# A mixture of experts on one core: token rows scattered into expert order, instead of a table of slots and gathers

## The chip, the cores and the metric

One core of a Trainium2 chip. The time is device microseconds of one execution of the whole program, from three runs of the kernel before; the profile is of a further execution.

## What is computed

The reference is one transformer layer for 16 sequences of 128 tokens and width 256, in float32: a projection with a low-rank adapter chosen per sequence, causal attention with 16 heads, a residual, a second projection chosen per sequence, and a layer of 16 experts of which each token takes 4. The part that the change touches is the last:

```python
logits = x @ router_weight.T + router_bias
top_val, top_idx = jax.lax.top_k(logits, TOP_K)
top_val = jax.nn.softmax(top_val, axis=-1)
router_scores = zeros.at[arange(T)[:, None], top_idx].set(top_val)
gate_up = einsum('th,ehd->etd', x, gate_up_proj) + gate_up_proj_bias
glu = gate * sigmoid(gate * ALPHA)
out = einsum('etd,edh->eth', (up + 1.0) * glu, down_proj) + down_proj_bias
out = (out * router_scores.T[:, :, None]).sum(axis=0)
```

Here `x` is `x2`, the output of the second projection: 2048 rows of 256 numbers. The kernel computes an expert only for the tokens that chose it: 8192 pairs of token and expert, in tiles of 128 rows, each tile of one expert.

## The kernel before, in words

**Phase one** runs over the 16 sequences ("batches"), in a software pipeline: a step `i` holds attention of batch `i`, projections of batch `i + 1` and the tail (output projection, `x2`, router) of batch `i - 1`; the placing of tokens of batch `i - 2` is in it too. Every engine has its own list of work, with semaphores between them; loops of two steps repeat it. VectorE's `place` (L882) turns the rank of a token within its expert into a slot number, 16 x 2048 slots in all, and makes for each of a token's four experts a pair of row number and gate (`pair`). GpSimd's `scatter` (L378) writes the pairs into `slot_table` in DRAM, four indirect DMAs of 128 pairs per batch. In the same queue of GpSimd stand `residual` (L362, which makes `xb`; VectorE's `x1_out` reads it) and `mask_k` (L369). SP stores `x2` to `x2_rows` (L302) and loads the experts' weights, one expert per step (L305, L307).

**Between the phases** VectorE counts tiles per expert and makes a plan, the expert of each tile and the table column it begins at (L955 to L966). SP loads the table (L342), TensorE picks the columns that are used by a matmul (L644), VectorE makes `row_of` and `weight_of` of them (L978, L980). TensorE runs filler matmuls, `keep_busy` (L432), meanwhile.

**Phase two** runs over `NT` = 79 tiles (64 full ones at least, the rest for experts whose last tile is not full). Per tile: GpSimd gathers 128 rows of `x2_rows` by `row_of` (L407); TensorE transposes them (L655), ScalarE copies them out (L772), TensorE multiplies by gate and up weights (L662), VectorE and ScalarE compute the gated unit (L990 to L1010 and L781), TensorE transposes it (L670) and multiplies by the down weights (L677), VectorE adds the bias and the gate (L1000) into `yb`, and GpSimd adds the 128 rows into `out` for even tiles, into `more_rows` for odd ones (L414, an indirect DMA that accumulates). An add waits for the add before it into the same tensor. There are four buffers `xg`, two `yb`, and two of most others. On TensorE a step of tile `t` is: transposition of tile `t + 1`, down product of tile `t - 3`, transposition back of `t - 2`, gate-up product of `t`. The loops are of four tiles; at the start of each, `experts` (L244) reads eight numbers of the plan into registers of the engine.

At the end SP loads `out` and `more_rows` in four parts, VectorE adds them (L1017), SP stores.

Of the kernel before, what the change touches and what calls it, by code (L numbers as in the profile page):

```python
# [29 lines left out]
RT = ROWS // 128  # L30
# [3 lines left out]
TK = TCOLS // 128  # L34
NTP = 80
EMPTY = float(ROWS + 2 * S)
# [7 lines left out]
def adaln_attn_moe(nc: bass.Bass, a, out):  # L44

    ctx = ExitStack()
    with ctx:
# [13 lines left out]
        table_flat = slot_table.rearrange("(q s) two -> q (s two)", q=128)  # L61
        table_by_col = slot_table.rearrange("(k c p) two -> c k (p two)", k=TK, c=128)

        small = sb("small", [128, 128 + 2 * E + CH + 2 * C + C * E + 2])
# [14 lines left out]
        pad_row = part(1)  # L81
# [36 lines left out]
        x2 = [sb(f"x2_{i}", [S, H]) for i in range(2)]  # L118
# [11 lines left out]
        pairs = sb("pairs", [S, 2 * TOPK * 2])  # L130
        pair = [pairs[:, i * 2 * TOPK:(i + 1) * 2 * TOPK].rearrange("p (j two) -> p j two", two=2) for i in range(2)]
# [7 lines left out]
        table = kM[:].rearrange("p c h t -> p (c h t)")[:, 0:TK * 256].rearrange("c (k p two) -> c k p two", k=TK, two=2)  # L139
# [13 lines left out]
        plan = P[0:1, 0].rearrange("p h s -> p (h s)").bitcast(I32)[:, 0:2 * S]  # L153
        pick = P[:, 1].rearrange("p h s -> p (h s)")[:, 0:TK * NTP].rearrange("p (k t) -> p k t", k=TK)
        zeros = hT[:].rearrange("p c t -> p (c t)").bitcast(BF16)

        def halves(t):
# [3 lines left out]
        xg = halves(WvT) + halves(WT)  # L161
# [5 lines left out]
        yb = halves(WqT)  # L167
        row_of = halves(WkT)[0][:, 0:NTP].bitcast(I32)
        weight_of = halves(WkT)[1][:, 0:NTP]
# [23 lines left out]
        s_tinit = sem("table_init_stored")  # L193
# [5 lines left out]
                 "pair_done selsum_done").split()  # L199
        z = {n: sem(n) for n in names}  # L200
        s_x1_stored = [sem(f"x1_stored{i}") for i in range(2)]
        s_x2_stored = [sem(f"x2_stored{i}") for i in range(2)]
        s_scattered = [sem(f"pairs_scattered{i}") for i in range(2)]
# [5 lines left out]
        s_table = sem("table_loaded")  # L209
        s_tableT = sem("tiles_picked")  # L210
        s_index = sem("indices_done")
        s_gathered = [sem(f"rows_gathered{i}") for i in range(4)]
# [31 lines left out]
        def experts(eng, engine, k):  # L244

            _, v = nc.values_load_multi_w_load_instructions(
                plan[0:1, bass.ds(k * 4, 8)], engines=(engine,), min_val=0, max_val=E - 1,
                skip_runtime_bounds_check_because="the plan keeps its numbers in this range")
            return v

        def tile_steps(eng, engine, full, hi, body):


            def four(k):
                v = experts(eng, engine, k)
                for u in range(4):
                    if not isinstance(k, int) or 4 * k + u < hi:
                        body(k * 4 + u, u, k, lambda back, u=u: v[PLAN_AT + u - back])
            four(0)
            with eng.Fori(0, full - 1) as j:  # L260
                four(j + 1)
            for k in range(full, (hi + 3) // 4):
                four(k)
# [9 lines left out]
        def _(sp):  # L273
# [43 lines left out]
            sp.dma_start(pairs[:], a["pairs"]).then_inc(s_rest, 16)  # L317
            late(0, 0, 0)

            sp.dma_start(table_flat, a["table"]).then_inc(s_tinit, 16)  # L320
            sp.wait_ge(s_init, 2)
            sp.dma_start(x2_rows[ROWS:ROWS + PADROWS], zrow[:]).then_inc(s_pad, 16)
# [16 lines left out]

            for par in range(2):  # L340
                sp.wait_ge(s_scattered[par], 16 * TOPK * (B // 2))
            sp.dma_start(table.rearrange("c k p two -> c k (p two)"), table_by_col).then_inc(s_table, 16)  # L342
# [14 lines left out]
        def _(pool):  # L357
# [4 lines left out]
            def residual(b, par, half):  # L362
                wait(pool, s_late[par], (half + 1) * 48)
                if isinstance(b, int) and b == 0:
                    pool.wait_ge(s_pad, 48)
# [12 lines left out]
            def scatter(b, bp):  # L378
                stand_alone(pool, (z["slotrow_done"], b + 1), (z["pair_done"], b + 1))
                if isinstance(b, int) and b == 0:  # L380
                    pool.wait_ge(s_tinit, 16)
# [16 lines left out]
            pool.wait_ge(s_index, 2)  # L398
            for par in range(2):
                pool.wait_ge(s_x2_stored[par], 16 * (B // 2))  # L400
                pool.wait_ge(s_x1_stored[par], 16 * (B // 2))
            pool.wait_ge(s_pad, 48)

            def gather(t):

                stand_alone(pool, (f["xgT_ready"], t - 3))
                pool.indirect_dma_start(  # L407
                    out=xg[t % 4][:], out_offset=None, in_=x2_rows,
                    in_offset=bass.IndirectOffsetOnAxis(ap=row_of[:, t:t + 1], axis=0)).then_inc(s_gathered[t % 4], 16)

            def add(t):
# [3 lines left out]
                    out=(out, more_rows)[t % ACCS], out_offset=bass.IndirectOffsetOnAxis(ap=row_of[:, t:t + 1], axis=0),  # L415
                    in_=yb[t % 2][:], in_offset=None, compute_op=ALU.add).then_inc(s_added[t % ACCS], 16)

            for t in range(4):
                gather(t)
            for t in range(NT + 3):  # L420
                if t + 4 < NT:
                    gather(t + 4)
                if t >= 3:
                    add(t - 3)
# [3 lines left out]
        def _(pe):  # L428
# [120 lines left out]
            def step(i, par, half):  # L549
# [18 lines left out]
                if isinstance(i, int) and i == 1:  # L568
                    pe.wait_ge(s_rest, 32)
# [65 lines left out]
            pe.matmul(M[0][0:1, 0:128], tile_of[:, 0:1], ident[:], start=True, stop=True)  # L635
            pe.matmul(M[0][:, 128:256], tile_of[:, 1:2].broadcast_to([128, 128]), ident[:], start=True, stop=True)\
                .then_inc(s_planrow, 1)
            keep_busy(30, onesb, causal)

            pe.wait_ge(s_plan, PLAN)  # L640
            pe.wait_ge(s_table, 16)
            for w in range(2):
                for k in range(TK):
                    m = pe.matmul(M[1][:, w * 128:w * 128 + NTP], table[:, k, :, w], pick[:, k, :],  # L644
                                  start=(k == 0), stop=(k == TK - 1))
            m.then_inc(s_tableT, 1)
# [4 lines left out]
            def xt(t, par, four, turn):  # L651
                wait(pe, s_gathered[four], (turn + 1) * 16)
                wait(pe, f["xgT_done"], t - 1)
                for c in range(C):
                    m = pe.transpose(XTB[par][:, c * 128:(c + 1) * 128], xg[four][:, c * 128:(c + 1) * 128], ident[:])  # L655
# [25 lines left out]
            def tstep(t, u, k, expert):  # L681
                par = u % 2
                if within(t, 1, NT):
                    xt(t + 1, 1 - par, (u + 1) % 4, k + (u + 1) // 4)
# [408 lines left out]
```

## Time and profile before

| | |
|---|---|
| median of 3 runs | 596.63 us (595.83 to 597.23) |
| profiled execution | 599.94 us |
| its span | 598.1 us |
| TensorE busy | 551.8 us (92%) |
| VectorE busy | 375.6 us (63%) |
| GpSimd busy | 343.5 us (57%) |
| ScalarE busy | 243.1 us (41%) |
| chain of waits that ended last | TensorE 55%, DMA 12%, issue 11%, GpSimd 10% |

Busy shares are means over phases with different limits. The span is split by time: phase one ends at about 293 us, the tiles begin with the first gate-up product at 312.11 us and the sums at the end start at 576.39 us.

### The profile page before, as it was taken

To read this page: it belongs to the slowest core of one execution; us is meant where nothing else is said; L and a number is where in the kernel's file an instruction comes from. 1 tells how busy PE (TensorE), PEld (TensorE's weight loads), DVE (VectorE), ACT (ScalarE), POOL (GpSimd) and SP (SyncE) were. 2 spreads that over 40 slices of the span, in tenths; PEclk is the share of its full clock that TensorE was granted. 3 is DMA by queue.
4 is the path that set the end of the run, shared out by engine and by line. 5 is a ranking of instruction groups with operands and counts; after the bars stand their busy time and mean duration, and the time that the engine had idled before them with its cause. 6 is when DMAs were issued, how large, how long until landed. Compare 5 with 4: busy or idle time off the path is not lost.

```text
span 598.1 us, 11572 instructions
## 1 busy us (share of the span) xinstructions
PE 551.8 (92%) x2870; PEld 377.2 (63%) x2871; DVE 375.6 (63%) x1077; ACT 243.1 (41%) x705; POOL 343.5 (57%) x275
## 2 busy tenths in 40 slices
PE   8999999999999999999889999999999999999800
PEld 4787777888877778887445655555555655556400
DVE  0546666555566665557408877777787777777712
ACT  2565555556655555565103333323333332333200
POOL 2321455554444555444536887888888888888520
PEclk9999999999999999999999999999999999999965
DMA  6933765654555544432013445454554545455468
GB/s 198 315 111 124 134 139 133 98 124 125 124 121 140 143 134 116 123 92 94 19 54 70 76 82 79 79 84 77 85 78 79 79 79 86 75 86 78 55 146 302
DMA packets 48904, 66.32 MB, mean 111 GB/s; under 512 B 9731, under 2 KB 39427, under 8 KB 48867
## 3 DMA queue, kind: packets, MB, share of 16 engines
q1 hardware_dynamic: 31666, 45.29, 28.3%
q0 software_dynamic: 17216, 20.79, 22.0%
q8 instruction: 8, 0.13, 0.1%
q14 instruction: 14, 0.11, 0.1%
HBM read 46.85 MB, written 19.46 MB: 111 GB/s over the span
## 4 chain that ended last, share of the span: by engine, by line
PE 55%; DMA 12%; issue 11%; POOL 10%; DVE 6%; DVEq 2%; SPq 2%; ACT 1%; POOLq 0%; ACTq 0%
PE bank L545 9%; PE bank L531 9%; DMA more_rows<-WqT,WkT 7%; PE bank L662 5%; PE bank L515 5%; PE bank L538 5%; POOL out_rows L414 4%; PE bank L508 3%; PE bank L456 3%; PE bank L677 2%; POOL more_rows L414 2%; PE bank L470 2%; PE bank L522 2%; PE bank L509 2%; POOL WvT L407 2%
## 5 line engine op out<-in xcount | busy, mean ns | idle before, releaser
L662 PE MATMUL bank<-We,PT 128*128 x316 | 150.1, 597 | 0.0
L374 POOL TENSOR_TENSOR kM<-kT,small 128x1024 f32<-128x1024 f32 x32 | 60.0, 1897 | 135.3 <-ACT kT L725 124.5
L677 PE MATMUL bank<-We,PT 128*128 x316 | 83.2, 386 | 11.1 <-ACT PT L785 10.9
L712 ACT ACTIVATE P<-P,nmax 128x128 f32<-128x128 f32 x256 | 82.7, 393 | 6.1 <-DVE nmax L812 5.5
L383 POOL DMA_INDIRECT slot_table<-pairs,slot_row x64 | 62.7, 979 | 28.2 <-issue 21.8
L662 PEld LDWEIGHTS bank<-We,PT 128*128 128x128 f32 x316 | 53.8, 190 | 39.0 <-issue 37.9
L414 POOL DMA_INDIRECT out_rows<-WqT,WkT x40 | 64.0, 1601 | 17.2 <-issue 11.5
L781 ACT ACTIVATE W<-P 128x256 f32<-128x256 f32 x79 | 32.9, 416 | 100.7 <-DVE P L993 100.7
L414 POOL DMA_INDIRECT more_rows<-WqT,WkT x39 | 62.0, 1591 | 16.4 <-issue 13.3
L990 DVE TENSOR_TENSOR P<-bank,be 128x512 f32<-128x512 f32 x79 | 54.1, 685 | 27.6 <-issue 16.8
L545 PEld LDWEIGHTS bank<-vaug,PT 128*128 128x128 f32 x512 | 62.2, 192 | 11.4 <-ACT PT L719 11.3
L677 PEld LDWEIGHTS bank<-We,PT 128*128 128x128 f32 x316 | 53.8, 190 | 20.7 <-issue 16.6
L772 ACT ACTIVATE PT<-bank 128x256 f32<-128x256 f32 x79 | 30.3, 383 | 89.4 <-PE bank L655 89.2
L531 PE MATMUL bank<-kM,qT 128*128 128x512 f32 x128 | 66.5, 603 | 0.0
L545 PE MATMUL bank<-vaug,PT 128*128 128x17 f32 x512 | 64.8, 259 | 0.5 <-ACT PT L719 0.5
L1000 DVE SCALAR_TENSOR_TENSOR WqT<-be,WkT,bank 128x256 f32<-128x256 f32 x79 | 37.6, 476 | 32.2 <-DMA more_rows<-WqT,WkT 18.1
L719 ACT ACTIVATE PT<-bank 128x512 f32<-128x512 f32 x64 | 38.2, 597 | 44.1 <-PE bank L538 43.3
L407 POOL DMA_INDIRECT WvT<-x_rows,WkT x40 | 41.0, 1025 | 20.4 <-DVE WkT L980 8.5
L407 POOL DMA_INDIRECT WT<-x_rows,WkT x39 | 41.5, 1065 | 12.3 <-issue 10.1
L812 DVE TENSOR_REDUCE nmax<-P 128x4 f32<-128x512 f32 x64 | 43.5, 679 | 1.2
L807 DVE TENSOR_TENSOR P<-bank,patterns 128x512 f32<-128x512 f32 x64 | 43.4, 678 | 1.3 <-PE bank L531 1.3
L538 PE MATMUL bank<-small,P 128*128 128x128 f32 x256 | 39.0, 275 | 0.0
(115 smaller groups left out, 817.1 us busy)
## 6 DMA issues: line engine op xcount, KB each, us to landing
We<-in_experts SPq DMA_DIRECT2D x16, 768.0 KB, 6.3
be<-in_expert_biases SPq DMA_DIRECT2D x16, 384.0 KB, 9.2
W<-in_W SPq DMA_DIRECT2D x16, 256.0 KB
more_rows<-xb SPq DMA_DIRECT2D x1, 2176.0 KB, 9.6
xT<-in_xT SPq DMA_DIRECT2D x16, 128.0 KB
xrow<-in_x SPq DMA_DIRECT2D x16, 128.0 KB
b<-in_b SPq DMA_DIRECT2D x16, 128.0 KB
out_rows<-x SPq DMA_DIRECT2D x16, 128.0 KB, 5.2
```

The costliest lines, as they stand in the source:

```text
L374: pool.tensor_tensor(out=kM[:, c], in0=kT[:, c, :].unsqueeze(1).broadcast_to([128, CH, S]), in1=kmask[:].unsqueeze(2).broadcast_to([128, C ...
L383: pool.indirect_dma_start(out=slot_table, out_offset=bass.IndirectOffsetOnAxis(ap=slot_row[bp][:, j:j + 1], axis=0), in_=pair[bp][:, j, :] ...
L407: pool.indirect_dma_start(out=xg[t % 4][:], out_offset=None, in_=x2_rows, in_offset=bass.IndirectOffsetOnAxis(ap=row_of[:, t:t + 1], axis= ...
L414: pool.indirect_dma_start(out=(out, more_rows)[t % ACCS], out_offset=bass.IndirectOffsetOnAxis(ap=row_of[:, t:t + 1], axis=0), in_=yb[t % ...
L531: pe.matmul(SC[g][:], qT[:, c, :], kM[:, c, n:n + GH, :].rearrange("p e t -> p (e t)"), start=True, stop=True).then_inc(z["scores_ready"], 1)
L538: m = pe.transpose(PB[g % 2][:, n * S:(n + 1) * S], P[:, g, n, :], ident[:])
L545: m = pe.matmul(PB[g % 2][:, n * (HD + 1):(n + 1) * (HD + 1)], PT[g % 2][:, n, :], vaug[par][:, g * GH + n, :], start=True, stop=True)
L662: m = pe.matmul(GU[par][:], xgT[par][:, c * 128:(c + 1) * 128], We[:, bass.ds(e * WE + c * 2 * D, 2 * D)], start=(c == 0), stop=(c == C - 1))
L677: m = pe.matmul(YB[par][:, 0:H], hhT[par][:, c * 128:(c + 1) * 128], We[:, bass.ds(e * WE + (C * 2 * D + c * H), H)], start=(c == 0), stop ...
L712: m = act.activation(P[:, g, n, :], P[:, g, n, :], ACT.Exp, bias=nmax[:, g, n:n + 1])
L812: dve.tensor_reduce(out=nmax[:, g], in_=P[:, g], axis=AX.X, op=ALU.max, negate=True).then_inc(z["max_done"], 1)
L990: dve.tensor_tensor(out=g2, in0=GU[par][:], in1=be[:, bass.ds(expert(0) * BE, 2 * D)], op=ALU.add)\
```

## The change

- `x2` gets 17 more columns: the token's number (as an integer) and 16 gates, one for each expert, zero where it isn't chosen. VectorE's `place` writes them.
- GpSimd scatters these rows of 273 numbers to `x_sorted` in DRAM, in expert order, four indirect DMAs of 128 rows per batch, instead of the pairs. Each expert has room for 17 x 128 rows.
- SP's store of `x2`, the table, its filling, its load, the picking and `row_of` and `weight_of` go.
- Behind the last row of each expert a tile of 128 pad rows is written (`pad_behind`): eight by SP, eight by ScalarE's queue, from DRAM to DRAM.
- A tile is loaded by a plain DMA from SP, a ring of eight buffers; the loads begin when all scatters and pads have landed. The add takes its row numbers from the tile's own column, the gate too is a column of the tile.
- There are four `yb` buffers, and the loops of phase two are of eight tiles, with twelve numbers read at each start on TensorE and VectorE, eight on SP.
- Between the phases TensorE runs 20 filler matmuls after the plan, not 30 and then 20.

The core of the diff:

```diff
-        x2_rows = nc.dram_tensor("x2_rows", [ROWS + PADROWS, H], F32, kind="Internal").ap()
-        slot_table = nc.dram_tensor("slot_table", [128 * TCOLS, 2], F32, kind="Internal").ap()
+        x_sorted = nc.dram_tensor("x_sorted", [TCOLS * 128, XW], F32, kind="Internal").ap()
+        x_tiles = x_sorted.rearrange("(t p) w -> t p w", p=128)
...
-        xg = halves(WvT) + halves(WT)
+        xg = [kMf[:, i * XW:(i + 1) * XW] for i in range(RING - 1)] + [WkT[:].rearrange("p c n -> p (c n)")[:, 0:XW]]
-        yb = halves(WqT)
+        yb = halves(WqT) + halves(WoT)
...
+        def pad_behind(eng, engine, lo, hi):
+            eng.wait_ge(s_first_pad, 1)
+            _, v = nc.values_load_multi_w_load_instructions(
+                first_pad[0:1, lo:hi], engines=(engine,), min_val=0, max_val=TCOLS * 128 - 128,
...
+            for i in range(hi - lo):
+                eng.dma_start(x_sorted[bass.ds(v[i], 128)], a["pad_tile"]).then_inc(s_pads, 16)
...
-                wait(sp, z["x2_done"], b + 1)
-                sp.dma_start(x2_rows[bass.ds(b * S, S)], x2[par][:]).then_inc(s_x2_stored[par], 16)
...
+            pad_behind(sp, mybir.EngineType.SP, 0, E // 2)
+            sp.wait_ge(s_plan, PLAN)
             for par in range(2):
                 sp.wait_ge(s_scattered[par], 16 * TOPK * (B // 2))
-            sp.dma_start(table.rearrange("c k p two -> c k (p two)"), table_by_col).then_inc(s_table, 16)
+            sp.wait_ge(s_pads, 16 * E)
+            def load(k):
+                v = planned(mybir.EngineType.SP, 1, k, 0, RING, TCOLS - 1)
+                for u in range(RING):
+                    if not isinstance(k, int) or RING * k + u < NT:
+                        wait(sp, s_added[u % 2], k * (RING // 2 * 16) + (u // 2 - 3) * 16)
+                        sp.dma_start(xg[u], x_tiles[bass.ds(v[u], 1)].rearrange("o p w -> (o p) w")).then_inc(s_loaded[u], 16)
...
             def scatter(b, bp):
-                stand_alone(pool, (z["slotrow_done"], b + 1), (z["pair_done"], b + 1))
+                stand_alone(pool, (z["slotrow_done"], b + 1), (z["token_done"], b + 1), (z["gate_done"], b + 1))
                 for j in range(TOPK):
                     pool.indirect_dma_start(
-                        out=slot_table, out_offset=bass.IndirectOffsetOnAxis(ap=slot_row[bp][:, j:j + 1], axis=0),
-                        in_=pair[bp][:, j, :], in_offset=None).then_inc(s_scattered[bp], 16)
+                        out=x_sorted, out_offset=bass.IndirectOffsetOnAxis(ap=slot_row[bp][:, j:j + 1], axis=0),
+                        in_=x2[bp][:], in_offset=None).then_inc(s_scattered[bp], 16)
...
-            def gather(t):
-                stand_alone(pool, (f["xgT_ready"], t - 3))
-                pool.indirect_dma_start(
-                    out=xg[t % 4][:], out_offset=None, in_=x2_rows,
-                    in_offset=bass.IndirectOffsetOnAxis(ap=row_of[:, t:t + 1], axis=0)).then_inc(s_gathered[t % 4], 16)
...
-                wait(dve, s_x2_stored[par], half * 16)
+                wait(dve, s_scattered[par], half * (16 * TOPK))
...
-                    wait(dve, s_added[par], k * 32 + (u // 2 * 16 - 32) + 16)
+                    wait(dve, s_added[par], k * (RING // 2 * 16) + (u // 2 - 2) * 16)
```

GpSimd's list at the start of phase two is the place of the main term. Before, gathers (L407) and adds (L414) stand in turn; `xgT_ready` counts transpositions, `yb_done` finished tiles, `rows_added0` and `rows_added1` landed adds.

```order
L407 DMA WvT<-x_rows,WkT 128x256
L407 DMA WT<-x_rows,WkT 128x256 x2
L407 DMA WvT<-x_rows,WkT 128x256 [waits xgT_ready] x2
L407 DMA WT<-x_rows,WkT 128x256 [waits xgT_ready] x2
L414 DMA out_rows<-WqT,WkT 2176x256 [waits yb_done]
L407 DMA WvT<-x_rows,WkT 128x256 [waits xgT_ready]
L414 DMA more_rows<-WqT,WkT 2176x256 [waits yb_done]
```

And now, behind the last scatters (L392):

```order
L392 DMA x_sorted<-x_1,slot_row 34816x273 x3
L414 DMA out_rows<-WqT,kM 2176x256 [waits yb_done,pad_rows_stored,x1_stored0,x1_stored1]
L414 DMA more_rows<-WqT,kM 2176x256 [waits yb_done]
L414 DMA out_rows<-WoT,kM 2176x256 [waits yb_done,rows_added0]
L414 DMA more_rows<-WoT,kM 2176x256 [waits yb_done,rows_added1]
```

The gathers are gone from this queue, and the adds alternate between two halves of `WqT` and two of `WoT`.

SP's list between the phases is the second place. Before, it waits for the scatters and loads the table into `kM` (L342), and its next work is the sums at the end (L349):

```order
L300 DMA out_rows<-x_1 128x256 [waits x1_done]
L302 DMA x_rows<-x_1 128x256 [waits x2_done]
L342 DMA kM<-slot_table 128x2x256 [waits pairs_scattered1,pairs_scattered0]
L349 DMA We<-out_rows 128x4x256 [waits rows_added1,rows_added0]
L349 DMA We<-more_rows 128x4x256
```

Now (the last of eight pads, then the first loads of tiles; TENSOR_LOAD reads numbers into registers):

```order
L264 ISA
L264 DMA x_sorted<-in_pad_tile 16x2184
L238 TENSOR_LOAD P [waits rows_scattered1,pad_rows_behind_experts_stored,rows_scattered0,plan_steps]
L349 ISA
L349 DMA kM<-x_sorted 128x273
```

The wait for the scatters is joined by one for the pads, and a read of registers stands between that wait and the first load.

VectorE's `place` of the last batch, ahead of the plan, is the third. Before:

```order
L885 TENSOR_TENSOR prod<-onehot,rank 128x64 [waits rank_done]
L888 TENSOR_REDUCE esum<-etop 128x1 [waits etop_done]
L892 TENSOR_REDUCE slot_row<-prod 128x4 [waits pairs_scattered1,prod_done]
L894 RECIPROCAL einv<-esum 128x1 [waits esum_done]
L895 TENSOR_SCALAR pairs<-pairs 128x4
L898 TENSOR_SCALAR pairs<-etop,einv 128x4 [waits einv_done]
L955 TENSOR_SCALAR cnt<-bank 128x16 [waits counts_ready]
```

Now:

```order
L873 TENSOR_TENSOR prod<-onehot,rank 128x64 [waits gsum_done,rank_done]
L876 TENSOR_REDUCE esum<-etop 128x1 [waits etop_done]
L879 TENSOR_REDUCE slot_row<-prod 128x4 [waits prod_done]
L881 RECIPROCAL einv<-esum 128x1 [waits esum_done]
L882 CAST x_1<-small 128x1
L884 TENSOR_TENSOR prod<-onehot,etop 128x64 [waits slotrow_done]
L887 TENSOR_REDUCE gate<-prod 128x16 [waits prod_done]
L891 TENSOR_SCALAR x_1<-gate,einv 128x16 [waits gsum_done,einv_done]
L946 TENSOR_TENSOR P<-bank,small 1x16 [waits counts_ready]
L947 TENSOR_SCALAR cnt<-bank 128x16
```

The two operations on `pairs` are replaced by four, and one that makes the pads' addresses (L946) comes ahead of the plan.

## Rows read from the trace of the kernel before

**Rows 1.** Table by stage: stretch and its length, busy time, clock, DMA share, GB/s.
```profile
98.00:201.00 103.00, 103.00 (x676) 81.77 (x676) 63.77 (x218) 58.69 (x174) 50.40 (x43) 1.00 0.54 125
345.00:440.00 95.00, 90.36 (x351) 54.60 (x350) 73.14 (x175) 30.36 (x88) 77.10 (x59) 1.00 0.50 81
```
**Rows 2.** Groups of GpSimd in phase two: busy us, mean ns | idle before.
```profile
L414 POOL DMA_INDIRECT out_rows<-WqT,WkT x40 | 64.0, 1601 | 17.2 <-issue 11.5 <-DVE WqT L1000 5.4 <-PE bank L655 0.3
...
L414 POOL DMA_INDIRECT more_rows<-WqT,WkT x39 | 62.0, 1591 | 16.4 <-issue 13.3 <-DVE WqT L1000 2.8 <-PE bank L655 0.3
...
L407 POOL DMA_INDIRECT WT<-x_rows,WkT x39 | 41.5, 1065 | 12.3 <-issue 10.1 <-PE bank L655 1.5 <-DVE WqT L1000 0.6
L407 POOL DMA_INDIRECT WvT<-x_rows,WkT x40 | 41.0, 1025 | 20.4 <-DVE WkT L980 8.5 <-issue 5.5 <-DVE WqT L1000 4.9
```
**Rows 3.** Order of time, gate-up products of tiles 0, 3, 10 and 78.
```profile
312.11 1.88 PE L662 MATMUL bank<-We,PT 128*128 x4
...
319.98 1.88 PE L662 MATMUL bank<-We,PT 128*128 x4
...
341.13 1.88 PE L662 MATMUL bank<-We,PT 128*128 x4
...
562.32 1.88 PE L662 MATMUL bank<-We,PT 128*128 x4
```
**Rows 4.** Who waited for whom: total us, times, longest.
```profile
DVE WqT L1000 <- DMA more_rows<-WqT,WkT: 18.1, 26, 1.8
```
**Rows 5.** The line of the adds (L414), from issue to landing.
```profile
DMA to landing us min/median/max: 3.5/3.8/4.1
```
**Rows 6.** Order of time and chain (middle two rows) between the phases.
```profile
293.45 0.23 DVE L898 TENSOR_SCALAR pairs<-etop,einv 128x4 f32<-128x4 f32 x1
...
298.27 3.73 DMA slot_table<-pairs,slot_row
302.06 2.92 DMA kM<-slot_table
...
306.09 4.48 PE L432 MATMUL bank<-patterns 128*128 128x512 bf16 x20
```
**Rows 7.** Waits at loop edges, and one edge in order of time.
```profile
DVE P L990 <- issue: 16.8, 17, 1.1
...
337.73 0.69 DVE L990 TENSOR_TENSOR P<-bank,be 128x512 f32<-128x512 f32 x1 [1.08 <-PE bank L662]
...
340.19 0.42 DVE L1010 SCALAR_TENSOR_TENSOR W<-P,W 128x256 f32<-128x256 f32 x1
...
340.92 0.38 PE L670 MATMUL bank<-small,W 128*128 128x128 f32 x2
```
**Rows 8.** Phase one in order of time, with idle time before in brackets.
```profile
151.87 0.73 POOL L367 TENSOR_TENSOR xb<-xrow,biases 128x256 f32<-128x256 f32 x1
...
154.07 0.40 DVE L833 TENSOR_TENSOR x<-bank,xb 128x256 f32<-128x256 f32 x1
...
158.42 0.18 DVE L821 RECIPROCAL rsum<-bank 128x4 f32<-128x4 f32 x1 [1.21 <-PE bank L545]
...
168.01 0.97 POOL L383 DMA_INDIRECT slot_table<-pairs,slot_row  x1 [0.30 <-issue]
...
178.00 0.42 DVE L840 TENSOR_TENSOR x<-bank,b 128x256 f32<-128x256 f32 x1 [2.01 <-PE bank L470]
```
**Rows 9.** DMA issues: count, KB each, median us from issue to landing.
```profile
be<-in_expert_biases SPq DMA_DIRECT2D x16, 384.0 KB, 9.2
...
more_rows<-xb SPq DMA_DIRECT2D x1, 2176.0 KB, 9.6
```
**Rows 10.** TensorE's clock at the end (by stage), and the first fillers.
```profile
572.00:573.00 1.00, 0.00 (x0) 0.00 (x0) 0.00 (x0) 0.00 (x0) 0.46 (x1) 0.50 0.56 48
...
1.18 4.40 PE L432 MATMUL bank<-hT 128*128 128x512 bf16 x11 [1.18 <-DVE hT L794]
```
**Rows 11.** The last write of `yb`, in order of time.
```profile
571.23 0.48 DVE L1000 SCALAR_TENSOR_TENSOR WqT<-be,WkT,bank 128x256 f32<-128x256 f32 x1 [1.64 <-DMA out_rows<-WqT,WkT]
```

More of the change, by code:

```diff
@@ L80, in adaln_attn_moe @@
         tile_id = part(1)
-        pad_row = part(1)
+        token_of = part(B)
         patterns = sb("patterns", [128, (GH + 2) * 128], BF16)
@@ L117, in adaln_attn_moe @@
         x1T = sb("x1T", [128, C, S])
-        x2 = [sb(f"x2_{i}", [S, H]) for i in range(2)]
+        x2 = [sb(f"x2_{i}", [S, XW]) for i in range(2)]
         x2T = sb("x2T", [128, C, S])
@@ L129, in adaln_attn_moe @@
         slot_row = [sb(f"slot_row{i}", [S, TOPK], I32) for i in range(2)]
-        pairs = sb("pairs", [S, 2 * TOPK * 2])
-        pair = [pairs[:, i * 2 * TOPK:(i + 1) * 2 * TOPK].rearrange("p (j two) -> p j two", two=2) for i in range(2)]
+        gate = sb("gate", [S, E])
         dtop = sb("dtop", [S, TOPK])
@@ L208, in adaln_attn_moe @@
         s_planrow = sem("plan_on_one_row")
[L209 to L212, printed above, removed]
+        s_first_pad = sem("first_pad_rows_known")
+        s_pads = sem("pad_rows_behind_experts_stored")
+        s_loaded = [sem(f"tile_loaded{i}") for i in range(RING)]
         s_added = [sem(f"rows_added{i}") for i in range(ACCS)]
@@ L251, in tile_steps, with eight @@
         def tile_steps(eng, engine, full, hi, body):
[L254 to L259, printed above, removed]
-            with eng.Fori(0, full - 1) as j:
-                four(j + 1)
-            for k in range(full, (hi + 3) // 4):
-                four(k)
+            def eight(k):
+                v = planned(engine, 0, k, PLAN_AT, PLAN_AT + RING, E - 1)
+                for u in range(RING):
+                    if not isinstance(k, int) or RING * k + u < hi:
+                        body(k * RING + u, u, k, lambda back, u=u: v[PLAN_AT + u - back])
+            eight(0)
+            with eng.Fori(0, full - 1) as j:
+                eight(j + 1)
+            for k in range(full, (hi + RING - 1) // RING):
+                eight(k)
+        def pad_behind(eng, engine, lo, hi):
+            eng.wait_ge(s_first_pad, 1)
+            _, v = nc.values_load_multi_w_load_instructions(
+                first_pad[0:1, lo:hi], engines=(engine,), min_val=0, max_val=TCOLS * 128 - 128,
+                skip_runtime_bounds_check_because="a count is at most the rows kept for an expert less 128")
+            for i in range(hi - lo):
+                eng.dma_start(x_sorted[bass.ds(v[i], 128)], a["pad_tile"]).then_inc(s_pads, 16)
         def within(t, off, n=B):
@@ L414, in add @@
                 pool.indirect_dma_start(
[L415 to L424, printed above, removed]
+                    out=(out, more_rows)[t % ACCS], out_offset=bass.IndirectOffsetOnAxis(ap=xg[t % RING][:, H:H + 1].bitcast(I32), axis=0),
+                    in_=yb[t % 4][:], in_offset=None, compute_op=ALU.add).then_inc(s_added[t % ACCS], 16)
+            for t in range(NT):
+                add(t)
         @block.tensor
@@ L634, in _, with xt @@
             pe.wait_ge(s_plan, PLAN_TILES)
[L635 to L641, printed above, removed]
             for w in range(2):
[L643 to L646, printed above, removed]
+                m = pe.matmul(M[0][0:1, w * 128:(w + 1) * 128], tile_of[:, w:w + 1], ident[:], start=True, stop=True)
+            m.then_inc(s_planrow, 1)
             keep_busy(20, onesb, causal)
             pe.wait_ge(s_experts, 16 * 2 * E)
-            def xt(t, par, four, turn):
-                wait(pe, s_gathered[four], (turn + 1) * 16)
+            def xt(t, par, slot, turn):
+                wait(pe, s_loaded[slot], (turn + 1) * 16)
                 wait(pe, f["xgT_done"], t - 1)
                 for c in range(C):
-                    m = pe.transpose(XTB[par][:, c * 128:(c + 1) * 128], xg[four][:, c * 128:(c + 1) * 128], ident[:])
+                    m = pe.transpose(XTB[par][:, c * 128:(c + 1) * 128], xg[slot][:, c * 128:(c + 1) * 128], ident[:])
                 m.then_inc(f["xgT_ready"], 1)
@@ L884, in place @@
                 wait(dve, z["rank_done"], b + 1)
+                wait(dve, z["gsum_done"], b)
                 dve.tensor_tensor(out=prod[:], in0=onehot[:], in1=rank[:].unsqueeze(1).broadcast_to([S, TOPK, E]),
```

111 lines of the change are left out of this document (50 added, 61 removed).

## The prediction

> **What bounds the kernel now.** I read the table by stage first, then the groups of the stage with the smallest TensorE share, then the order of time there. In phase one (98 to 201 us) TensorE is busy 103.00 of 103 us; in phase two (345 to 440) only 90.36 of 95, at full clock, while GpSimd is busy 77.10 [rows 1]. So phase one is TensorE's, and phase two is not quite. The groups say why: per tile GpSimd issues one gather, mean 1025 or 1065 ns, and one add, mean 1601 or 1591 ns, each behind a gap of about 0.30 us (12.3 in 39 for the one gather) [rows 2]: 1.05 + 1.60 + 0.60 = 3.25 us a tile. TensorE's gate-up products show both paces: tile 3 starts at 319.98 and tile 10 at 341.13, 21.15 us for 7 tiles, 3.02 each, while GpSimd's backlog is not yet felt; tile 78 starts at 562.32, so tiles 3 to 78 take 242.34 us, 3.23 each [rows 3]. That is GpSimd's 3.25. The way from GpSimd to TensorE is VectorE: it waits 18.1 us in 26 waits for the adds into `more_rows`, because `yb` has two buffers [rows 4].
>
> **Phase two, the main term.** The 79 gathers leave GpSimd. What stays there is 1.60 + 0.30 = 1.90 us a tile, below TensorE's 3.02, and four `yb` buffers let VectorE run four tiles ahead of the adds instead of two. Late next is TensorE itself: its matmuls, weights and tile count don't change. The pace goes from 3.23 to 3.02 over 75 tiles: 242.34 - 75 x 3.02 = **-15.8 us**. The loads now go through SP's queue: 139,776 bytes a tile instead of 131,072, issued when the add of eight tiles before has landed. That tile's `yb` is written while VectorE works on tile t-6, and tile t is transposed ahead of the product of tile t-1: some ten microseconds at 3.02 a tile, in which an add (3.5 to 4.1 us [rows 5]) and a load (the table's 256 KB took 2.92 [rows 6]) fit with about 3 to spare. Nothing else is queued on SP then.
>
> **Loop edges.** Every four tiles VectorE now stands 1 us still while its sequencer reads eight expert numbers: 16.8 us in 17 waits [rows 7]. TensorE bears that: at 337.73 VectorE begins a tile after such an edge and ends it at 340.61, and TensorE takes the result at 340.92 [rows 7], 0.31 us to spare. After the change the edge comes every eight tiles with twelve numbers. By count it is 1.0 x 12 / 8 = 1.5 us, 0.5 more than now and 0.2 beyond the spare. The bound below is 0 (the slow VectorE instruction after the edge, which ran beside a GpSimd add, may be fast again), the bound above 0.5 at nine edges. I take 0.1 each: **+1.0 us**.
> The Trainium skill, "Runtime: NRT & Kernel Launch", section "Instruction fetch mechanics", gives about 200 ns per register for such a load even in bulk. By that the twelve cost 2.4 us; the row's eight in about 1.0 are nearer 125 ns, so the trace speaks against it, though part of a load may be hidden in the row.
>
> **Phase one.** GpSimd's 64 scatters now move rows of 1092 bytes instead of pairs of 8. Their price isn't in the trace: below stands the scatter of pairs at 0.97 [rows 8] and the gathers of 1024-byte rows at 1025 to 1065; above, the adds of 1024-byte rows at 1.60 [rows 2]. The gather is nearest (same rows, no arithmetic), so 1.0, that is nothing. Cover: behind the four scatters GpSimd computes `xb` (ends 152.60), and VectorE first uses it at 154.07, 1.47 us later [rows 8]. VectorE gets three more small operations per batch and loses one; by their like (0.22 for the product, 0.26 for the reduction, and gaps) +0.6 us, hidden where it idles 1.21 us for TensorE right behind them [rows 8]. New is a wait: `x2` may be overwritten only when the scatters of two batches before have landed. Now the last of four is issued at 168.01 and `x2` is written at 178.00 [rows 8], 10 us later, against 3.73 for landing pairs [rows 6]; four scatters of 140 KB may take twice that and stay hidden. Removed are SP's store of `x2` and the filling of the table: neither is waited for. Sum 0.
>
> **Between the phases.** Today the last scatter has landed at 302.06; then come the table (2.92), picking, gather, and the first product at 312.11: 10.05 us [rows 3, 6]. Now the pads decide. VectorE ends batch 15 at 293.68 today [rows 6]; +0.6, then the first-pad sum, and SP and ACT each read eight addresses (1.0 by the edge's row) and issue from about 295.8. Sixteen pads are 2.24 MB, and the nearest row is the zero fill of 2176 KB, 9.6 us to landing [rows 9]: 305.4. The last scatters share the engines: 0.56 MB more at that rate, 2.4 us, at most 307.8. I take 306.6. Then SP reads eight tile numbers (1.0), issues two loads (0.6), the second lands (2.9, as the table's 256 KB did), transposition and copy take about 0.4 each with TensorE on both tiles: 311.9, **-0.2 us**. Bounds: pads hidden behind the scatters (-3.5) and pads at half that rate (+9).
> The Trainium skill, "DMA: Bandwidth & Descriptors", section "Specifications", gives a fabric ceiling of 435 GB/s. By it the pads take 5.1 us as an estimate and the sum is some 4 us lower; the row is 232 GB/s, wait and issue included, and I keep the row.
>
> **TensorE's clock.** Thirty filler matmuls and the picking go; twenty fillers (4.48 us [rows 6]) end near 302, and then TensorE idles 7 to 9 us, where today it has short gaps. At the end of phase two, with no product left, the granted clock is 0.50 by 572 [rows 10]: 1.2 instead of 2.4 GHz. I expect that here. The price is in the first row of the kernel: 11 fillers took 4.40 us at the start [rows 10], 20 took 4.48 later, 0.40 against 0.22 each, so 2 us lost until it is back: **+2.0 us** (0 if the grant holds, 4 if it comes back late).
>
> **The end.** VectorE's last `yb` at 571.23 waited 1.64 us for an add two tiles back [rows 11]; with four buffers it does not: **-1.6 us**. The sums behind it are the same.
>
> **Sum.** -15.8 + 1.0 - 0.2 + 2.0 - 1.6 = -14.6 us. The profiled execution took 599.94, so 585.3; it stands 3.31 above the median of 596.63, so against the median **582.0 us**.
>
> **Rivals.**
> 1. *Scatters at the add's price.* 1.60 instead of 0.98 makes the four 2.5 us longer; 1.0 of it outlasts the cover before VectorE uses `xb`, and with the 0.6 of new work VectorE is 0.4 to 1.0 late at what TensorE waits for, in 14 batches: 6 to 14 us on 582, about 592. For it: the add is also an indirect write of whole rows to memory. Against: the gathers.
> 2. *Register reads set the loop.* If the twelve reads cost twice the eight (the two old edges in one), VectorE is 0.7 us too late at nine edges: +6, about 587. For it: the 0.31 us of spare. Against: a read of many numbers has a fixed part. It is the page's rule above at work.
> 3. *GpSimd was not the pace.* If VectorE holds phase two at 3.23 by itself (its six operations and the edge come to nearly 3 us), the main term is nil: about 597, no change. Against: tiles 3 to 10 ran at 3.02 with the same VectorE work and an edge in it.
> 4. *Slower: `x2` waits for its scatters.* Place: VectorE's wait ahead of the `x2` sum, with everything of TensorE behind it. While the scatters move, SP has 1.1 MB of expert weights in the same engines; those biases take 9.2 us to land [rows 9]. Up to 10 us from the last scatter's issue is hidden; each microsecond more costs 14. The gain is eaten from 11 us on; at 12 it is 582 + 28 = 610. For it: 8.9 MB more in phase one at a DMA share already at 0.54 [rows 1]. Against: that share leaves nearly half, and pairs land in 3.73.
>
> **How the numbers follow.** Forecast 0.67, rival 1 0.10, rival 2 0.08, rival 3 0.05, rival 4 0.07; 0.03 is left for the good ends together (pads hidden, grant kept, no edge): about 575. The range runs from 575, over the forecast's own 577 to 587 and rival 2, to 590, the near half of rival 1. What a measurement can tell from no change is about 0.2%, 1.2 us. Faster: forecast, good ends, rivals 1 and 2, 0.88; same: rival 3, 0.05; slower: rival 4, 0.07.
>
> **What would show it.** Right: gate-up products 3.02 us apart to the end, VectorE's waits for adds gone, GpSimd busy about 1.6 us a tile, phase one still TensorE's without a gap, the first product near 312 with pads as its releaser, TensorE's clock at half for some microseconds there. Wrong: scatters well above 1 us, VectorE's `x2` sum waiting for a DMA, TensorE waiting for a loaded tile, or edges after which TensorE stands still.

## The result, and the profile after

The changed kernel takes **582.73 us** (median of 4 runs, 582.10 to 583.86); the kernel before takes 596.93 on the same chip (595.83 to 597.31). The ratio is 0.9767, 95% interval 0.9746 to 0.9788: 14.2 us less, where 14.6 were forecast (582.0, range 575 to 590). The profiled executions differ by 17.9 us of span (598.1 and 580.2): that of before stood 3.0 us above its median (599.94 against 596.93), that of after 0.6 below.

The table by stage for phase two and the groups of GpSimd (busy us, mean ns | idle before), as in [rows 1, 2]:

```profile
345.00:440.00 95.00, 95.00 (x376) 58.33 (x375) 78.89 (x190) 33.95 (x95) 50.19 (x31) 1.00 0.52 90
```
```profile
L392 POOL DMA_INDIRECT x_sorted<-x,slot_row x64 | 62.9, 982 | 28.8 <-issue 16.6 <-DVE x L891 12.2
...
L414 POOL DMA_INDIRECT out_rows<-WoT,kM x20 | 33.2, 1660 | 35.0 <-DVE WoT L982 32.1 <-issue 2.3 <-DMA out_rows<-WqT,kM 0.7
...
L414 POOL DMA_INDIRECT more_rows<-WqT,kM x20 | 31.2, 1562 | 25.5 <-DVE WqT L982 23.0 <-issue 2.5
```

TensorE has no gap left where it was busy 90.36 of 95 us, GpSimd went from 77.10 to 50.19 and now waits for VectorE's `yb`. The first line on GpSimd answers a term of phase one: a scatter of 128 rows of 1092 bytes holds its queue for 982 ns, one of pairs of 8 bytes 0.97 us [rows 8].

TensorE's gate-up products of tiles 0 to 3 and 78, answering to [rows 3]:

```profile
311.66 2.86 PE L648 MATMUL bank<-We,PT 128*128 x4
...
314.58 1.88 PE L648 MATMUL bank<-We,PT 128*128 x4
...
317.57 1.91 PE L648 MATMUL bank<-We,PT 128*128 x4
...
320.62 1.88 PE L648 MATMUL bank<-We,PT 128*128 x4
...
547.24 1.88 PE L648 MATMUL bank<-We,PT 128*128 x4
```

From tile 3 to 78 it is now 226.62 us instead of 242.34, 3.02 a tile to the end. These rows split the 17.9 us of span: up to the first product -0.45, from it to tile 3 +1.09 (8.96 instead of 7.87; the first product takes 2.86 us), tiles 3 to 78 -15.72, behind tile 78 -2.8.

The last write of `yb`, answering to [rows 11]:

```profile
554.47 0.48 DVE L982 SCALAR_TENSOR_TENSOR WoT<-be,kM,bank 128x256 f32<-128x256 f32 x1 [1.55 <-PE bank L663]
```

Between the phases, the chain's two longest pieces (start, us) and what SP's queue waited for (total us, times, longest):

```profile
300.76 6.37 DMA x_sorted<-in_pad_tile
307.92 2.03 DMA kM<-x_sorted
```
```profile
SPq L341 <- DMA x_sorted<-x,slot_row: 5.2, 1, 5.2
SPq L342 <- DMA x_sorted<-in_pad_tile: 0.6, 1, 0.6
```

The chain names the pads, which landed at 307.13. SP's waits add what the chain hides: the last scatters had landed only 0.6 us before. The last of them was issued at 299.05, so it took some 7.5 us to land, where pairs took 3.73 [rows 6].

### The profile page after: what moved, and what is told of

The parts are those of the page before. It is cut to its first block, busy times and chain, and to the rows that moved or that the text cites. A ratio compares the mean times of both kernels' runs of the same rounds, so it can differ in the third digit from the quotient of the medians.

```text
span 580.2 us, 11586 instructions
## 1 busy us (share of the span) xinstructions
PE 539.3 (93%) x2832; PEld 374.4 (65%) x2833; DVE 381.8 (66%) x1106; ACT 244.5 (42%) x705; POOL 262.3 (45%) x196
## 4 chain that ended last, share of the span: by engine, by line
PE 90%; DMA 3%; SPq 2%; DVE 2%; issue 1%; POOL 0%; ACT 0%; DVEq 0%; POOLq 0%; ACTq 0%
PE bank L648 23%; PE bank L663 11%; PE bank L540 9%; PE bank L526 9%; PE bank L510 5%; PE bank L533 5%; PE bank L641 3%; PE bank L503 3%; PE bank L656 3%; PE bank L451 3%; PE bank L465 2%; PE bank L517 2%; PE bank L427 2%; PE bank L504 2%; PE bank L493 2%; DMA We<-more_rows 1%
## 5 line engine op out<-in xcount | busy, mean ns | idle before, releaser
L392 POOL DMA_INDIRECT x_sorted<-x,slot_row x64 | 62.9, 982 | 28.8 <-issue 16.6
L414 POOL DMA_INDIRECT out_rows<-WqT,kM x20 | 32.9, 1647 | 48.1 <-DVE WqT L982 45.8
L414 POOL DMA_INDIRECT out_rows<-WoT,kM x20 | 33.2, 1660 | 35.0 <-DVE WoT L982 32.1
L641 PEld LDWEIGHTS bank<-small,kM 128*128 128x128 f32 x140 | 19.8, 143 | 45.3 <-issue 44.5
L414 POOL DMA_INDIRECT more_rows<-WqT,kM x20 | 31.2, 1562 | 25.5 <-DVE WqT L982 23.0
L987 DVE SCALAR_TENSOR_TENSOR W<-W,kM,P 128x256 f32<-128x256 f32 x70 | 33.9, 485 | 5.5 <-ACT W L768 2.4
```

Source lines behind the costliest of these rows:

```text
L392: pool.indirect_dma_start(out=x_sorted, out_offset=bass.IndirectOffsetOnAxis(ap=slot_row[bp][:, j:j + 1], axis=0), in_=x2[bp][:], in_offse ...
L414: pool.indirect_dma_start(out=(out, more_rows)[t % ACCS], out_offset=bass.IndirectOffsetOnAxis(ap=xg[t % RING][:, H:H + 1].bitcast(I32), a ...
```

## Experiments

Ratios are to the kernel before, run beside each; it took 598.38 to 599.28 us on these chips. The changed kernel, run again on one of them, is the yardstick.

| kernel | us | ratio, 95% interval |
|---|---|---|
| changed, again | 584.41 | 0.9750 (0.9736 to 0.9763) |
| changed, two `yb` | 585.06 | 0.9774 (0.9757 to 0.9791) |
| before, four `yb` | 592.85 | 0.9903 (0.9885 to 0.9920) |
| changed, gathers back | 598.60 | 1.0008 (0.9991 to 1.0026) |
| changed, 54 fillers | 581.73 | 0.9719 (0.9703 to 0.9735) |
| full tiles first | 582.74 | 0.9724 (0.9710 to 0.9737) |
| late pads | 578.00 | 0.9643 (0.9629 to 0.9658) |
| late pads, 40 + 4 fillers | 578.80 | 0.9664 (0.9647 to 0.9680) |
| late pads, awaited late | 576.38 | 0.9616 (0.9597 to 0.9634) |
| pads from SBUF | 586.33 | 0.9777 (0.9759 to 0.9796) |
| numbers read twice, one set unused | 584.37 | 0.9741 (0.9721 to 0.9761) |
| numbers read twice, both used | 613.50 | 1.0264 (1.0236 to 1.0291) |

The yardstick:

> The changed kernel itself, unaltered, as the yardstick of this call and for the earlier experiments, whose chip ran the kernel before at 598.38 us instead of 596.93. Expected 0.977 of the kernel before: 582 to 585 us, by every theory.

584.41 us, 0.9750 of the kernel before: by these ratios the others are compared.

### What made phase two faster: the gathers or the buffers

Two buffers in the changed kernel:

```
-yb = halves(WqT) + halves(WoT)
+yb = halves(WqT)
-in_=yb[t % 4][:]
+in_=yb[t % 2][:]
-wait(dve, s_added[par], k * 64 + (u // 2 - 2) * 16)
+wait(dve, s_added[par], k * 64 + (u // 2 - 1) * 16)
```


> The changed kernel with two yb buffers instead of four, so that VectorE again waits for the add of two tiles before; no gather comes back. Theory (the gathers in GpSimd's queue set the 3.23 us of a tile before, the buffers only carried it to VectorE): gate-up products stay 3.02 us apart, VectorE waits little for adds except at the end, where the wait of about 1.6 us comes back: 583 to 585 us. Rival (the two buffers were the cause): 3.2 us a tile again, 14 to 16 us more, about 597 us.

Four buffers in the kernel before (the same lines the other way):

> The kernel before with four yb buffers instead of two, gathers and index table as they were. Theory (GpSimd's queue is the pace): 3.25 us of gather and add a tile stay, products stay 3.23 apart, VectorE's waits for adds shrink but TensorE then waits for the gathered rows; only the last wait at the end goes: 594 to 597 us. Rival (the buffers were the cause): 3.02 us a tile and about 582 us.

Gathers back in the changed kernel, into buffers that nobody reads:

```
+def gather(t):
+    stand_alone(pool, (f["xgT_ready"], t - 3), (s_spare[t % 2], t // 2 * 16))
+    pool.indirect_dma_start(out=spare[t % 2], out_offset=None, in_=x_rows,
+        in_offset=IndirectOffsetOnAxis(ap=x2[t % 2][:, H:H + 1].bitcast(I32), axis=0))
-for t in range(NT):
-    add(t)
+for t in range(4):
+    gather(t)
+for t in range(NT + 3):
+    if t + 4 < NT: gather(t + 4)
+    if t >= 3: add(t - 3)
```


> The changed kernel with one indirect gather of 128 rows of 1024 bytes a tile put back into GpSimd's queue, in the old order between the adds, into two spare buffers that nobody reads. Theory (the queue time of the gathers was the cost, not the rows that they bring): GpSimd is back at 3.25 to 3.3 us a tile, products move to 3.2 to 3.3 apart, 597 to 602 us. Rival (what counted was waiting for the gathered rows or the index table): 3.02 us a tile, about 583 us.

The same stretch of the table in the three kernels, in this order:

```profile
345.00:440.00 95.00, 95.00 (x379) 58.64 (x378) 79.05 (x190) 33.54 (x95) 50.75 (x32) 1.00 0.55 90
```
```profile
345.00:440.00 95.00, 94.98 (x366) 55.84 (x365) 78.39 (x183) 32.73 (x91) 77.01 (x60) 1.00 0.50 80
```
```profile
345.00:440.00 95.00, 93.64 (x362) 55.16 (x362) 76.76 (x180) 32.64 (x90) 77.02 (x60) 1.00 0.62 125
```

GpSimd's busy time stands ahead of the last three columns: 50.75, 77.01, 77.02 us. Where the gathers are in its queue it is at 77, whoever reads what they bring, and tiles 3 to 78 take 3.15 and 3.21 us each (319.30 to 555.25, and 321.69 to 562.31); where they are not, 3.02 (321.17 to 548.01 with two buffers). At 77 the queue is full: with some 60 gaps of 0.3 us it fills the 95. The gathers back cost the whole gain: 598.60 against 598.38. So the queue time was the cost, and the rival of that run falls. Nor is it the traffic of the gathers: the loads of tiles land in 2.2 us with them and in 2.3 without (medians of 330 to 560 us).

How the queue reaches TensorE differs. In the kernel before it goes by VectorE, which waits for landed adds [rows 4]. With four buffers and in the third kernel TensorE's weight loads wait for rows, once gathered, once loaded by SP, whose loads wait for adds (one row of each; total us, times, longest):

```profile
PEld bank L655 <- DMA WvT<-x_rows,WkT: 21.0, 28, 0.9
```
```profile
PEld bank L656 <- DMA kM<-x_sorted: 41.3, 51, 1.9
```

The third kernel is 5.7 us of span slower than the second: 2.4 by tile 3, since its transition is the changed kernel's, and 4.7 from tile 3 to 78, less 1.4 at the end. Why its pace is 3.21 and not 3.15 isn't settled.

The buffers alone were expected to be worth 4 us at most and gave 5.5. With two, GpSimd and VectorE held each other up: GpSimd's adds waited for `yb` 8.2 us in all, 3.5 of them once at the start [rows 2], and a `yb` for the add of two tiles before. With four the adds start 3.14 us apart (320.78 to 565.98, 78 steps) instead of 3.22. From tile 3 to 78 the buffers alone take off 6.4 us, the change with two buffers 15.5. Once the gathers are gone two buffers do nearly as well (1.4 us by the ratios, whose intervals overlap).

### Loop edges

The changed kernel's sequencers read twelve numbers at an edge; the rows of the reads, first of before (eight numbers), then of after:

```profile
L246 DVEq TENSOR_LOAD <-P x21: 599/800/915, 306.9 to 569.1; - x21
L246 PEldq TENSOR_LOAD <-P x21: 587/592/783, 310.6 to 564.9; - x21
```
```profile
L238 DVEq TENSOR_LOAD <-P x11: 846/851/1401, 298.0 to 552.5; - x11
L238 PEldq TENSOR_LOAD <-P x11: 846/852/1033, 310.1 to 549.1; - x11
```

A first attempt at doubling the read did not double it:

```
+if engine == DVE:
+    planned(engine, 0, k, PLAN_AT, PLAN_AT + RING, E - 1)
 v = planned(engine, 0, k, PLAN_AT, PLAN_AT + RING, E - 1)
```


> The changed kernel in which VectorE and its sequencer read the twelve expert numbers twice at each of the ten edges; the second copy is the one used. Theory (with four yb buffers and GpSimd out of the way VectorE has half a microsecond of idle time in each tile, so that an edge is hidden): at most 0.2 us for each edge, 584 to 586 us where the changed kernel takes 584.4. Rival (the edges sit at the limit, as my prediction had it with 0.31 us to spare): 0.7 to 1.2 us for each of nine, 591 to 595 us.

Its trace has 11 reads on VectorE's queue, as many as the changed kernel's: the unused set had been dropped on the way to the chip (the expectation's words on the second copy are wrong). So 584.37 is one more time of the changed kernel and says nothing of edges. The next one uses both sets:

```
 v = planned(engine, 0, k, PLAN_AT, PLAN_AT + RING, E - 1)
+w = planned(engine, 0, k, PLAN_AT - 1, PLAN_AT + RING, E - 1) if engine == DVE else v
-lambda back: v[PLAN_AT + u - back]
+lambda back: w[PLAN_AT + u - back - 1] if w is not v and back else v[PLAN_AT + u - back]
```


> The changed kernel in which VectorE's sequencer reads twelve expert numbers twice at each edge and uses both sets (one for the gate-up bias and the gate, the other for the output bias), so that neither is dropped; one read takes 0.85 us in the changed kernel. At an edge there VectorE begins a tile 0.72 us later than at other tiles and is ready 0.38 us before TensorE takes the result. Theory (the edge is inside the spare, but only just): a second read is 0.85 us more, 0.47 beyond the spare, at nine edges about 4 us: 588 to 590 us where the changed kernel takes 584.4. Rival (VectorE's wait of up to 1.2 us for the product hides edges altogether): 584 to 585 us.

The reads around one edge (min/median/max ns), and TensorE's products there:

```profile
L238 DVEq TENSOR_LOAD <-P x2: 858/1918/2977, 420.8 to 421.8; - x2
```
```profile
422.26 1.88 PE L649 MATMUL bank<-We,PT 128*128 x4
...
426.93 1.12 PE L664 MATMUL bank<-We,PT 128*128 x4 [2.57 <-ACT PT L773]
...
428.11 1.88 PE L649 MATMUL bank<-We,PT 128*128 x4
```

The second read took 2.98 us, not 0.85, so the size expected is far off. What the run was for can still be read: an edge lengthened by about 3.1 us (the second read and the gap before it) moves the next product by 5.85 - 3.02 = 2.83 us. All but 0.2 to 0.3 us of it comes through. Edges of the changed kernel cost nothing, but they lie a few tenths inside the limit; VectorE's waits of up to 1.2 us for products don't hide more, and that rival falls. One edge of the changed kernel shows the same spare:

```profile
358.91 0.69 DVE L972 TENSOR_TENSOR P<-bank,be 128x512 f32<-128x512 f32 x1 [0.28 <-PE bank L648]
...
362.65 0.69 DVE L972 TENSOR_TENSOR P<-bank,be 128x512 f32<-128x512 f32 x1 [1.19 <-PE bank L648]
...
364.93 0.42 DVE L992 SCALAR_TENSOR_TENSOR W<-P,W 128x256 f32<-128x256 f32 x1
```
```profile
365.73 0.38 PE L656 MATMUL bank<-small,W 128*128 128x128 f32 x2
```

VectorE begins the tile after the edge 3.74 us behind the tile before, 0.72 more than 3.02, ends it at 365.35, and TensorE takes the result at 365.73, 0.38 us later. Why the second read is so long stays open: it follows another at once, and it also starts four bytes later.

### Between the phases: the wait for the pads, or their traffic

The plan lists all full tiles first and the partly filled ones behind them, so the first eight loads need no pads. There are at least 48 full tiles whatever the router chooses.

```
-cnt = counts + 127
+cnt = counts
...
+n = counts >> 7 for each expert, then sixteen ones
...
-sp.wait_ge(s_pads, 16 * E)
 load(0)
+sp.wait_ge(s_pads, 16 * E)
```


> The plan puts the full tiles of all experts ahead of the partly filled ones, so that the first eight loads need no pad rows and wait for the scatters alone; the pads are issued where they were. Same tiles, same work. Theory as predicted (the wait for the pads sets the first load): the loads start with the scatters' landing, which SP saw 0.6 us before the pads': 0.5 us less than the changed kernel, or more if a wait for sixteen pads hides something. Rival (not the wait but the pads' traffic sets it, by slowing the last scatters from about 4 us to 7): no difference that can be measured, within 0.6 us of the changed kernel, and the scatters land near 306.5 us as before.

In the second kernel the pads are also issued later:

```
-pad_behind(sp, SP, 0, E // 2)
 sp.wait_ge(s_plan, PLAN)
...
 load(0)
+pad_behind(sp, SP, 0, E // 2)
+pad_behind(sp, SP, E // 2, E)
 sp.wait_ge(s_pads, 16 * E)
...
-pad_behind(act, Activation, E // 2, E)
```


> As the kernel with full tiles first, and the sixteen pads are issued by SP behind the first eight loads, where nothing needs them for a hundred microseconds; ACT issues none. Theory (the pads' traffic holds back the last scatters): these land about 4 us after their issue, near 304 us, the loads take 2.0 us, and the first product starts 307 to 308 us instead of 311.7: 3.5 to 4.5 us less than the changed kernel. Rival (the scatters of 1092-byte rows take their 6 to 7 us by themselves): at most 1 us less.

The chain at the last scatter (start, us to landing), first with the pads beside it, then without:

```profile
298.70 7.49 DMA x_sorted<-x,slot_row
306.99 2.15 DMA kM<-x_sorted
```
```profile
298.78 2.52 DMA x_sorted<-x,slot_row
...
319.31 3.72 DMA x_sorted<-in_pad_tile
324.24 2.17 DMA kM<-x_sorted
328.00 1.72 PE bank L651 x4
```

The same four scatters land 7.49 us after the last issue beside the pads and 2.52 without. Not waiting for the pads gave 1.7 us, more than the 0.5 that were priced, though the intervals of the two ratios touch; moving their traffic away gave 4.7 more. The first product starts at 310.84 and 305.72 instead of 311.93 in the yardstick. Both causes act, and the traffic is the larger. The last three rows show the new wait: the ninth tile's load now waits for pads that land at 323.0.

So the last version awaits them ahead of the 41st tile:

```
 load(0)
...
-sp.wait_ge(s_pads, 16 * E)
-with sp.Fori(0, NT // RING - 1) as j:
-    load(j + 1)
+with sp.Fori(0, 4) as j:
+    load(j + 1)
+sp.wait_ge(s_pads, 16 * E)
+with sp.Fori(0, NT // RING - 5) as j:
+    load(j + 5)
...
-keep_busy(8, onesb, causal)
+keep_busy(18, onesb, causal)
...
-keep_busy(20, onesb, causal)
+keep_busy(26, onesb, causal)
```


> As the kernel with late pads, but SP waits for them only ahead of the 41st tile's load (partly filled tiles come behind the 48th at the earliest); and ahead of the plan 18 instead of 8 fillers, behind it 26 instead of 20, so that TensorE's clock holds without the fillers outlasting the first load. Theory: the first product stays near 305.7 us, the ninth tile no longer waits for the pads, about 0.9 us less than with late pads: 576.5 to 577.5 us, the fastest version. Rival (the ninth tile is not held by the pads but by the add of eight tiles before): 578 us.

It is the fastest of all: 576.38 us, 8 less than the changed kernel by the ratios (0.9616 against 0.9750). Of this 1.6 is new since the late pads; the intervals of these two overlap slightly, and the later wait and the changed fillers were not run apart. SP's waits for pads are gone, and products are 3.02 us apart from the fourth on.

The pads from SBUF, in the changed kernel:

```
+sp.wait_ge(z["h_ready"], B)
+sp.dma_start(pad_sb, a["pad_tile"]).then_inc(s_tinit, 16)
...
-eng.dma_start(x_sorted[bass.ds(v[i], 128)], a["pad_tile"])
+eng.dma_start(x_sorted[bass.ds(v[i], 128)], pad_sb)
```


> The changed kernel with the pads written from a copy of the pad tile in SBUF instead of from memory. Same places, same queues, same bytes written. Theory (reading the pad tile from memory is half of the pads' work in the DMA engines): pads and last scatters land 1 to 3 us sooner, 1 to 3 us less than the changed kernel. Rival (the number of descriptors or the writing decides): the same time, or more, since 128 rows of 1092 bytes each are moved one by one.

586.33 us, 1.6 more than the changed kernel by the ratios; the last pads took 8.54 us to land, in the yardstick 6.74. The intervals overlap slightly, so slower isn't certain, but the copy in SBUF is no help.

### TensorE's clock

The table by stage of the changed kernel at the transition; the granted clock is the last column but two:

```profile
301.00:302.00 1.00, 0.90 (x5) 0.20 (x2) 0.00 (x0) 0.00 (x0) 0.00 (x0) 1.00 1.12 367
...
305.00:306.00 1.00, 0.00 (x0) 0.00 (x0) 0.00 (x0) 0.00 (x0) 0.00 (x0) 1.00 0.70 284
306.00:307.00 1.00, 0.00 (x0) 0.00 (x0) 0.00 (x0) 0.00 (x0) 0.00 (x0) 0.90 0.09 35
307.00:308.00 1.00, 0.00 (x0) 0.00 (x0) 0.00 (x0) 0.00 (x0) 0.00 (x0) 0.50 0.00 0
...
313.00:314.00 1.00, 1.00 (x3) 0.39 (x2) 0.00 (x0) 0.00 (x0) 0.00 (x0) 0.69 0.35 117
314.00:315.00 1.00, 1.00 (x5) 0.48 (x4) 0.32 (x1) 0.22 (x1) 0.00 (x0) 1.00 0.00 0
```

TensorE's fillers end at 301.90, the clock falls to half late in the microsecond from 306 and is back by 314. In the kernel before, the same column shows 1.00 at the start, where the prediction took its price for half the clock:

```profile
0.00:4.00 4.00, 2.82 (x7) 1.06 (x9) 0.38 (x6) 1.28 (x1) 0.52 (x5) 1.00 0.46 117
```

More fillers:

```
-keep_busy(20, onesb, causal)
+keep_busy(54, onesb, causal)
```


> The changed kernel with 54 instead of 20 filler matmuls ahead of phase two, so that TensorE is busy until the first tile has landed. Theory (the idle stretch drops the granted clock to 0.50 and the first tiles pay for it): granted clock 1.00 throughout, first transposition 0.38 instead of 0.66 us, first product 1.88 instead of 2.86 us, 1.1 to 1.6 us less: 581.1 to 581.6 us. Rival (the clock drop is hidden behind other waits): 582.7 us, no change.

Two rows of TensorE there, and its clock behind them:

```profile
309.99 0.41 PE L641 MATMUL bank<-small,kM 128*128 128x128 f32 x2 [1.13 <-DMA kM<-x_sorted]
...
311.35 2.93 PE L648 MATMUL bank<-We,PT 128*128 x4
```
```profile
312.00:313.00 1.00, 1.00 (x2) 0.34 (x1) 0.00 (x0) 0.00 (x0) 0.00 (x0) 0.52 0.91 284
```

It took 1.9 us less than the changed kernel by the ratios, but not as expected: the clock fell all the same, at 312, behind waits of 1.13 and 0.70 us, and the first product still took 2.93 us. The transposition before it did run at full clock, 0.41. The gain in the trace is 1.0 us by tile 3 against the yardstick (320.39 and 321.43) and only 0.2 against the first profile (320.62), so half of the 1.9 or more is not explained.

In the late-pads kernel fillers were also put between the first two transpositions:

```
-keep_busy(20, onesb, causal)
+keep_busy(40, onesb, causal)
...
 xt(0, 0, 0, 0)
+keep_busy(4, onesb, causal)
```


> As the kernel with late pads, with 40 instead of 20 fillers ahead of the first transposition and 4 between the first and the second, so that TensorE has no gap of a microsecond between phase one and phase two. Theory (the gaps of 1.13 and 0.70 us behind the 54 fillers were enough to lose the clock): granted clock 1.00 throughout, first product 1.88 us long, 1 to 1.6 us less than with late pads alone. Rival (the clock falls for another reason than the gaps, or its price is hidden): no difference, or up to 1 us more where fillers outlast the loads.

The clock held at 1.00 and the first product took 1.88 us, but it began at 307.90 instead of 305.72, because the fillers outlasted the load; the time is 0.8 us more, which is not clear of noise. With late pads alone the first product took 1.88 as well: there is no long idle stretch left to fill. (There the clock dipped to 0.50 at 300 us, under the fillers, and was back at 302. Why it fell behind two short waits in one kernel and not in others with waits of 0.70 to 0.79 us isn't settled.)

## Why the prediction was right, point by point

- **Phase two, -15.8.** Measured -15.72. Right in place and size: GpSimd's queue was the pace and TensorE's 3.02 is next. One sentence was too simple. That 3.23 "is GpSimd's 3.25" left out that two buffers made GpSimd wait for VectorE; with four the same queue did 3.14. The forecast did not suffer, since the change brings both, and TensorE's 3.02 is the limit then.
- **Loop edges, +1.0.** Measured 0: VectorE still begins a tile 0.72 us late at an edge, but TensorE's products are 3.02 apart across all of them. The step that failed is "by count it is 1.0 x 12 / 8 = 1.5 us". Twelve numbers take 0.85 us on VectorE's queue where eight took 0.80. The spare of 0.31 was the right place to look (0.38 now), as the doubled read shows.
The Trainium skill, "Runtime: NRT & Kernel Launch", section "Instruction fetch mechanics", with its 200 ns a register, would make twelve 2.4 us, as an estimate; the row's 0.85 is 71 ns each.
- **Phase one, 0.** Right. Scatters cost 982 ns, so the add's price (rival 1) is refuted; the sum into `x2` waits for TensorE alone, so rival 4 is too. TensorE is busy 103.00 of 103 us from 98 to 201, as before.
- **Between the phases, -0.2.** The first product came 0.45 us earlier, nearly as forecast, and the pads decided (307.13 against 306.6). But "pads decide" was half of it: the prediction let the scatters slow the pads by 2.4 us and did not ask what the pads do to the scatters, which they held for 5 us. Reading eight tile numbers took SP 0.54 us instead of 1.0, the load 2.03 instead of 2.9, so that the first product came 4.5 us behind the pads, where 5.3 were added up. That the term came out is partly luck: pads later and a shorter way behind them nearly cancel.
Here 2.24 MB took 11.9 us from the first issue (295.19) to the last landing (307.13), about 190 GB/s, and the zero fill's 232 [rows 9] was the nearer guide.
The Trainium skill, "DMA: Bandwidth & Descriptors", section "Specifications", states its ceiling of 435 GB/s, 5.1 us for the pads as an estimate, for SBUF's ports, while these copies go from DRAM to DRAM.
- **TensorE's clock, +2.0.** It fell where forecast. Its price was 1.1 us by tile 3, and 1.6 in the yardstick's profile: under the forecast, inside 0 to 4. The reading behind the price was looser than it looked: the table by stage shows a grant of 1.00 at the kernel's start, so half the clock was inferred there from the 0.40 us of a filler. Fillers under a grant of 0.50 do start 0.43 us apart (late pads, 299.4 to 300.7).
- **The end, -1.6.** The last write of `yb` no longer waits for an add [rows 11] but for TensorE's product. Behind tile 78 the span is 2.8 us shorter: 1.5 up to the issue of the last add (8.76 instead of 10.22), and 1.3 in the sums, which were forecast the same. They differ between executions of the changed kernel too: from that issue to the end it is 24.2 us here, 25.7 in the yardstick's profile and 25.6 before.
- **The rivals on register reads and on VectorE's pace** (2 and 3) fell: edges cost nothing, and VectorE, 78.89 us busy in 95, follows at 3.02.
- **The sum, -14.6.** The medians differ by 14.2, which is closer than the terms are. By the rows, -0.45, +1.09, -15.72 and -2.8 make the 17.9 us of span of the first profiles, 3.0 of it because the profiled execution of before took longer than its median. In the yardstick's profile the same pieces are -0.2, +1.6, -15.7 and -1.0, together -15.3. The main term carries the forecast; that the small ones and the executions chosen leave only 0.7 us is luck.

## What to carry to other kernels

Count the queue time of an engine that only issues DMAs as you count arithmetic: 79 indirect gathers at about 1.0 us and a gap held TensorE back, while plain loads of tiles from SP's idle queue cost no time here. When work is moved into a gap between stages, ask what its traffic does to the transfers that the gap already waits for: the pads cost more by slowing the scatters than by being waited for. The remedy was to order the work so that what needs the pads comes last, and to look then for the next wait that they set.

## What the runs showed of the hardware

- An indirect scatter of 128 rows holds GpSimd for 0.98 us whether a row has 8 or 1092 bytes; a gather of 1024-byte rows 0.99 to 1.07 (means of groups), an add of such rows 1.56 to 1.66.
- The last of four scatters of 140 KB lands 2.5 us after its issue alone and 7.5 us beside 2.24 MB of pads.
- The same pads, written from SBUF as 128 rows each, took 8.54 us to land behind the last issue; copied from DRAM to DRAM they took 6.37 and 6.74.
- A second read of twelve registers right behind a first took 2.98 us, the first 0.86; the cause is open.
